# Causal mask inside the score matmul, second norm on ScalarE, router with stationary weights

## The diff under test

- The four stacks of queries and of keys get 128 rows instead of 97. Rows 97 to 127 hold constants (powers of two), whose products over the contraction add a large negative number to S above the diagonal. The mask matmul of S is gone; S contracts over 128 rows, C still over 97. The constants are made at the start by GpSimd, replicated by ScalarE and sent into each stack once. Row 96 of the query stack is set to zero by a small transfer before each reuse.
- The second layer norm's scaling moves from VectorE to ScalarE; GpSimd makes its bias from the mean and the inverse deviation, and mean and variance are written straight into the rows.
- In the router the weights (padded to 32 columns) are stationary and the tokens stream. The logits, with experts on partitions, are copied by ScalarE and turned back by a TensorE transpose one unit later.
- The loads of expert weights come in pieces of half the size, and the first ones are spread over eight steps instead of four.

The core of the diff:

```diff
-MASKED = -1e30
+Q_MASK = tuple(2.0 ** e for e in (116, 90, 64, 38, 12))
+K_MASK = tuple(-(2.0 ** e) for e in (-93, -67, -41, -15, 11))
...
-        def load_w1(eng, e, q):
-
-            eng.dma_start(raw[q][:, 0:KC * F].rearrange("p (k f) -> p k f", k=KC),
-                          W1[bass.ds(e, 1)].rearrange("a (k p) f -> p (a k) f", p=P)).then_inc(d_raw[q], 16)
-
-        def load_w2(eng, e, q):
-
-            eng.dma_start(raw[q][:, KC * F:].rearrange("p (c d) -> p c d", c=FC),
-                          W2[bass.ds(e, 1)].rearrange("a (c p) d -> p (a c) d", p=P)).then_inc(d_raw[q], 16)
+        def load_w1(eng, e, q, k):
+
+            eng.dma_start(raw[q][:, k * F:(k + 1) * F],
+                          W1[bass.ds(e, 1), k * P:(k + 1) * P].rearrange("a p f -> p (a f)")).then_inc(d_raw[q], 16)
+
+        def load_w2(eng, e, q, k):
+
+            c0 = k * FC // KC
+            eng.dma_start(raw[q][:, (KC + k) * F:(KC + k + 1) * F].rearrange("p (c d) -> p c d", c=FC // KC),
+                          W2[bass.ds(e, 1), c0 * P:(c0 + FC // KC) * P].rearrange("a (c p) d -> p (a c) d", p=P)
+                          ).then_inc(d_raw[q], 16)
...
+        kmask8, qmask8 = (t[KS_ROWS:, :, :].rearrange("p a b -> p (a b)").bitcast(BF16) for t in (x2t, xn2))
...
-            sp.wait_ge(v_ones, 1)
-            for i in range(RING):
-                sp.dma_start(ks[i][KS_ROWS:KS_ROWS + 1, :, :], onesb[0:H * GT // P, :]).then_inc(d_ones, 16)
...
+            def fixed_rows(i):
+
+                for stack, rows_of, more in ((ks[i], kmask8, 1), (qs[i], qmask8, 2)):
+                    sp.wait_ge(a_mask, more)
+                    sp.dma_start(stack[KS_ROWS:, :, :].rearrange("p h t -> p (h t)").rearrange(
+                                     "p (a c) -> p a c", c=MASKS * S),
+                                 rows_of.unsqueeze(1).to_broadcast([P - KS_ROWS, H * GT // S // MASKS, MASKS * S])
+                                 ).then_inc(d_fixed[i], 16)
+
+            fixed_rows(0)
+            fixed_rows(1)
...
+                    if g.off >= RING:
+                        sp.dma_start(qs[g.slot][KS_ROWS:KS_ROWS + 1, :, :], qmask[0:H * GT // P, :]).then_inc(d_zero[g.slot], 16)
...
+                if 1 <= i < RING - 1:
+                    fixed_rows(i + 1)
...
-                if BLANKS < i <= BLANKS + 4:
-                    e, half = divmod(i - BLANKS - 1, 2)
-                    load_half[half](sp, e, e)
+                if BLANKS < i <= BLANKS + 4 * KC:
+                    e, quarter = divmod(i - BLANKS - 1, 2 * KC)
+                    load_half[quarter // KC](sp, e, e, quarter % KC)
...
+            def mask_rows():
+
+
+                per, at = len(Q_MASK), KS_ROWS + 1
+                pool.memset(kmask[:, :], K_MASK[-1]).then_inc(p_kmask, 1)
+                pool.memset(qmask[:, :], Q_MASK[-1]).then_inc(p_qmask, 1)
+                for n, c in enumerate(range(per - 1, -1, -1)):
+                    pool.wait_ge(p_kmask, n + 1)
+                    pool.affine_select(out=kmask[:, :], in_=kmask[:, :], compare_op=ALU.is_ge,
+                                       fill=K_MASK[c - 1] if c else 0.0, base=per * at - c - 1, pattern=[[1, S]],
+                                       channel_multiplier=-per).then_inc(p_kmask, 1)
+                pool.wait_ge(p_kmask, per + 1)
+                pool.affine_select(out=kmask[:, :], in_=kmask[:, :], compare_op=ALU.is_ge, fill=1.0, base=-at,
+                                   pattern=[[0, S]], channel_multiplier=1).then_inc(p_kmask, 1)
+                for n, c in enumerate(range(per - 1, -1, -1)):
+                    pool.wait_ge(p_qmask, n + 1)
+                    pool.affine_select(out=qmask[:, :], in_=qmask[:, :], compare_op=ALU.is_ge,
+                                       fill=Q_MASK[c - 1] if c else 0.0, base=per * at - c, pattern=[[1, S]],
+                                       channel_multiplier=-per).then_inc(p_qmask, 1)
+                pool.wait_ge(p_qmask, per + 1)
+                pool.affine_select(out=qmask[:, :], in_=qmask[:, :], compare_op=ALU.is_ge, fill=0.0,
+                                   base=per - 1 - per * at, pattern=[[-1, S]], channel_multiplier=per
+                                   ).then_inc(p_qmask, 1)
...
+            mask_rows()
...
-                        pool.tensor_tensor(mv2[:, :, 1], ve2[:, :], halfneg[:, 0:GB], ALU.pow).then_inc(p_rs2, 1)
+                        if g.off == 0:
+                            pool.wait_ge(v_minus, 1)
+                        pool.tensor_tensor(mm2[:, :], h[:, GB * g.off:GB * (g.off + 1), D + 1], minus[:, 0:GB], ALU.mult
+                                           ).then_inc(p_mm2, 1)
+                        pool.tensor_tensor(h[:, GB * g.off:GB * (g.off + 1), D + 2], ve2[:, :], halfneg[:, 0:GB], ALU.pow
+                                           ).then_inc(p_rs2, 1)
+                        wait(pool, p_rs2, g.times(1, 1))
+                        wait(pool, p_mm2, g.times(1, 1))
+                        pool.tensor_tensor(mr2[:, :], mm2[:, :], h[:, GB * g.off:GB * (g.off + 1), D + 2], ALU.mult
+                                           ).then_inc(p_mr2, 1)
...
+            def spread_rows():
+
+                for dst, src, done in ((kmask8, kmask, p_kmask), (qmask8, qmask, p_qmask)):
+                    act.wait_ge(done, len(Q_MASK) + 2)
+                    act.activation(dst.rearrange("p (a t) -> p a t", t=S),
+                                   src[KS_ROWS:, :].unsqueeze(1).to_broadcast([P - KS_ROWS, MASKS, S]), ACT.Copy
+                                   ).then_inc(a_mask, 1)
...
+                def second_norm(g):
+
+                    wait(act, p_mr2, g.times(1, 1))
+                    wait(act, pe_x2T, g.times(1))
+                    if g.off == 0:
+                        for ring in d_fixed:
+                            act.wait_ge(ring, 32)
+                    for b in range(GB):
+                        row = h[:, GB * g.off + b, :]
+                        last = act.activation(xn2[:, b, :], row[:, 0:D], ACT.Identity, bias=mr2[:, b:b + 1],
+                                              scale=row[:, D + 2:D + 3])
+                    last.then_inc(a_xn2, 1)
...
+                if i == 0:
+                    spread_rows()
                 scores(0)
...
                 values(g4, 1)
+                if g5 and not final(g5):
+                    second_norm(g5)
...
+                if g5:
+                    wait(act, pe_lg, g5.times(1, 1))
+                    act.activation(lgs[:, :], logit_bank(g5)[0:GB * 32, 0:S], ACT.Copy).then_inc(a_lg, 1)
...
+                if g4 and final(g4):
+                    second_norm(g4)
...
-                        pe.matmul(dst[:, :], identb[:, :], maskb[:, :, :], start=True, stop=False)
                         for j in range(4):
                             hh = (u % QUADS) * 4 + j
                             last = pe.matmul(dst[:, j * S:(j + 1) * S],
-                                             qs[g.slot][0:KS_ROWS, hh, b * S:(b + 1) * S],
-                                             ks[g.slot][0:KS_ROWS, hh, b * S:(b + 1) * S],
-                                             start=False, stop=(j == 3))
+                                             qs[g.slot][:, hh, b * S:(b + 1) * S],
+                                             ks[g.slot][:, hh, b * S:(b + 1) * S], start=True, stop=True)
...
-                                             ks[g.slot][:, hh, b * S:(b + 1) * S],
-                                             qs[g.slot][:, hh, b * S:(b + 1) * S], start=True, stop=True)
+                                             ks[g.slot][0:KS_ROWS + 1, hh, b * S:(b + 1) * S],
+                                             qs[g.slot][0:KS_ROWS + 1, hh, b * S:(b + 1) * S], start=True, stop=True)
...
-                        for b in range(GB):
-                            for k in range(KC):
-                                last = pe.matmul(logit_bank(g)[:, b * E:(b + 1) * E], x2t[:, k, b * S:(b + 1) * S],
-                                                 wgs[:, k, :], start=(k == 0), stop=(k == KC - 1))
+                        for k in range(KC):
+                            for b in range(GB):
+                                last = pe.matmul(logit_bank(g)[32 * b:32 * b + 32, 0:S], wgs[:, k, :],
+                                                 x2t[:, k, b * S:(b + 1) * S], start=(k == 0), stop=(k == KC - 1))
                         last.then_inc(pe_lg, 1)
+                    if g and s == 7:
+                        wait(pe, a_lg, g.times(1, 1))
+                        pe.transpose(logit_bank(g)[:, 0:GB * 32], lgs[:, :], identf[0:GB * 32, 0:GB * 32]
+                                     ).then_inc(pe_lgT, 1)
...
-                def second_norm(g):
-
-                    if g:
-                        wait(dve, p_rs2, g.times(1, 1))
-
-                        dve.tensor_copy(h[:, bass.ds(g.times(GB), GB), D + 1:D + 3], mv2[:, :, :])
```

(125 more changed lines are left out.)

11 lines of the change are left out of this document (4 added, 7 removed).

## The computation

```python
def _L0_attn_ref(X, q_proj, k_proj, v_proj, o_proj):
    q = jnp.einsum('hkd,bsd->bhsk', q_w, X)
    k = jnp.einsum('hkd,bsd->bhsk', k_w, X)
    v = jnp.einsum('hkd,bsd->bhsk', v_w, X)
    scores = jnp.einsum('bhqk,bhsk->bhqs', q, k) * scale
    causal = jnp.tril(jnp.ones((S, S), dtype=bool))
    scores = jnp.where(causal, scores, jnp.asarray(-jnp.inf, dtype=scores.dtype))
    attn = jax.nn.softmax(scores, axis=-1)
    attn_out = jnp.einsum('bhqs,bhsk->bhqk', attn, v)
    return jnp.einsum('hdv,bhsv->bsd', o_w, attn_out)
...
def _L0_ffn_ref(x, wg, W1, b1, W2, b2):
    logits = xf @ wg
    scores = jax.nn.softmax(logits, axis=-1)
    top1 = jnp.argmax(scores, axis=-1)
    combine_w = jnp.take_along_axis(scores, top1[:, None], axis=1)[:, 0]
    oh = jax.nn.one_hot(top1, E, dtype=jnp.int32)
    rank = jnp.take_along_axis(jnp.cumsum(oh, axis=0), top1[:, None], axis=1)[:, 0] - 1
    valid = rank < capacity
...
    h = jax.nn.gelu(jnp.einsum('ecd,edf->ecf', eb, W1) + b1[:, None, :], approximate=False)
    y = jnp.einsum('ecf,efd->ecd', h, W2) + b2[:, None, :]
...
    out_flat = jnp.where(valid[:, None], gathered, 0.0) * combine_w[:, None]
...
h = _L0_tok_ref(L0_tok_weight, x)
h = h + _L0_attn_ref(_layernorm(h, axis=-1), L0_attn_q_proj, L0_attn_k_proj, L0_attn_v_proj, L0_attn_o_proj)
h = h + _L0_ffn_ref(_layernorm(h, axis=-1), L0_ffn_wg, L0_ffn_W1, L0_ffn_b1, L0_ffn_W2, L0_ffn_b2)
```

## Baseline

| what | value |
|---|---|
| time, median of 3 | 621.98 us (621.16 to 622.57) |
| the profiled execution's own time | 621.5 us |
| its span | 619.6 us |
| TensorE matmul busy, whole span | 581.8 us (94%) |
| VectorE, ScalarE, GpSimd busy, whole span | 68%, 56%, 42% |
| 20 to 40 us: TensorE busy, granted clock, DMA share | 13.18 of 20 us, 0.84, 0.90 |
| 40 to 60 us: the same | 17.04 of 20 us, 0.82, 0.75 |
| 180 to 220 us: TensorE, VectorE, ScalarE, GpSimd busy | 40.00, 35.67, 22.64, 23.18 of 40 us |
| 180 to 220 us: granted clock, DMA share | 1.00, 0.67 |
| 310 to 330 us: TensorE, VectorE busy | 17.98, 12.13 of 20 us |
| 380 to 600 us: TensorE busy | 220.00 of 220 us |

### Profiler output for the unedited kernel

One profiled execution on the slowest core, in us unless ns is written; L12 is line 12 of the kernel. 1 busy time (PEld: TensorE's weight loads), 2 busy tenths in 40 slices (PEclk: granted clock), 3 DMA queues, 4 the chain that ended last, 5 costly groups with the idle time before them and its releaser, 6 DMA issues.

```text
span 619.6 us, 14358 instructions
## 1 busy us (share of the span) xinstructions
PE 581.8 (94%) x5357; PEld 498.1 (80%) x5357; DVE 418.6 (68%) x1073; ACT 346.2 (56%) x708; POOL 258.5 (42%) x316
## 2 busy tenths in 40 slices
PE   5878999999999999999998899999999999999991
PEld 3557677877787777787665499999999999999990
DVE  7335678988898888888766656575756565656521
ACT  2314555565555556555462386767676767676720
POOL 5536777765566665555563300303030303030303
PEclk9977999999999999999999999999999999999996
DMA  4687876756777644556111350333332333320101
GB/s 125 162 270 211 268 238 211 237 164 207 244 243 222 199 147 129 155 163 224 36 37 69 96 164 1 106 111 106 113 114 103 108 107 102 112 80 2 34 1 32
DMA packets 42821, 84.39 MB, mean 136 GB/s; under 512 B 6846, under 2 KB 33011, under 8 KB 39104
## 3 DMA queue, kind: packets, MB, share of 16 engines
q1 hardware_dynamic: 35840, 70.66, 36.5%
q0 software_dynamic: 6144, 12.67, 6.7%
q10 hardware_dynamic: 768, 0.13, 0.1%
HBM read 52.64 MB, written 31.74 MB: 136 GB/s over the span
## 4 chain that ended last, share of the span: by engine, by line
PE 83%; DVE 7%; DMA 4%; issue 2%; POOL 2%; ACT 1%; POOLq 0%; SPq 0%; ACTq 0%; DVEq 0%
PE M L602 14%; PE M L1192 9%; PE S L1175 9%; PE PV L1192 9%; PE C L1175 9%; PE PV L752 6%; PE S L631 6%; PE C L648 4%; PE S L634 4%; PE M L554 3%; PE M L617 2%; PE M L711 2%; PE C L1142 2%; DMA ks<-k_parts 2%; PE M L1130 1%
## 5 line engine op out<-in xcount | busy, mean ns | idle before, releaser
L1053 POOL DMA_INDIRECT out_dram<-ys,xs x48 | 50.7, 1057 | 212.3 <-DVE ys L1244 202.6
L432 POOL TENSOR_SCALAR_AFFINE_SELECT pt<-pt 128x512 f32<-128x512 f32 x128 | 81.4, 637 | 81.3 <-ACT pt L473 80.3
L473 ACT ACTIVATE pt<-C 128x512 f32<-128x512 f32 x128 | 76.4, 597 | 65.5 <-PE C L648 63.4
L832 DVE TENSOR_REDUCE mx<-S 128x4 f32<-128x512 f32 x128 | 86.6, 681 | 7.7 <-PE S L634 7.2
L1257 DVE TENSOR_TENSOR hl<-gl,hh 128x324 fp32r<-128x324 f32 x128 | 63.4, 496 | 37.3 <-ACT hh L1093 37.0
L1093 ACT ACTIVATE hh<-gl 128x324 fp32r<-128x324 f32 x128 | 59.2, 469 | 0.0
L631 PE MATMUL S<-maskb,identb 128*128 128x512 bf16 x128 | 51.2, 400 | 7.3 <-DMA ks<-k_parts 6.2
L752 PE MATMUL PV<-pt,va 128*32 128x128 f32 x1024 | 54.1, 285 | 0.9 <-ACT os L480 0.8
L634 PEld LDWEIGHTS S<-ks,qs 96*128 96x128 bf16 x512 | 40.8, 99 | 16.2 <-issue 1.8
L634 PE MATMUL S<-ks,qs 96*128 96x128 bf16 x512 | 51.1, 223 | 0.0
L648 PE MATMUL C<-qs,ks 97*128 97x128 bf16 x512 | 50.3, 220 | 0.1
(11 more groups left out here) (165 smaller groups left out, 1702.8 us busy)
## 6 DMA issues: line engine op xcount, KB each, us to landing
w_raw<-in_L_ffn_W_dram SPq DMA_DIRECT2D x16, 1024.0 KB, 9.0
qs<-q_parts SPq DMA_DIRECT2D x48, 256.0 KB, 4.2
ks<-k_parts SPq DMA_DIRECT2D x48, 256.0 KB, 5.2
q_parts<-qp SPq DMA_DIRECT2D x16, 384.0 KB, 2.5
k_parts<-kp SPq DMA_DIRECT2D x16, 384.0 KB, 2.7
rows_of_slots<-w_raw SPq DMA_DIRECT2D x6, 877.5 KB, 8.3
xs<-rows_of_slots SPq DMA_DIRECT2D x7, 658.1 KB
out_dram<-h SPq DMA_DIRECT2D x16, 256.0 KB, 5.3
```

Of the source, the lines that this page charges most:

```text
L432: pool.affine_select(out=buf[:, :, :], in_=buf[:, :, :], compare_op=ALU.is_ge, fill=0.0, base=0, pattern=[[0, 4], [1, S]], channel_multipl ...
L473: act.activation(pt[u % 4][:, :, :], bC[u % 2][:, :].rearrange("p (j t) -> p j t", j=4), ACT.Exp, scale=SCALE).then_inc(a_exp, 1)
L832: dve.tensor_reduce(mx[g.slot][:, 4 * (u % QUADS):4 * (u % QUADS) + 4, u // QUADS], bS[u % 2][:, :].rearrange("p (j t) -> p j t", j=4), AX ...
```

## On the chip

The kernel now needs 2.4% less time.

The changed kernel took 607.31 us (median; 606.05 to 608.56), the kernel before 621.57 us beside it: a ratio of 0.9761, 95% interval 0.9737 to 0.9784. It is faster by 2.4%, 14.3 us. The profiled execution took 608.49 us, with a span of 606.7 us.

A forecast was written before the change was run, and what follows sets the result against it. TensorE was taken to bound the attention phase, with VectorE next at 89% busy. The sum 29 + 6 - 8 - 5 - 1 = 21 us gave 601 us; the prediction was 602 us, range 594 to 611.

The forecast's parts named there:

- the tail's cost: After the last group's steady steps: the dependent chain gets longer, costing 1 us.
- the mask matmul's saving: TensorE's attention stream: each mask matmul removed saves 0.23 us, 128 of them 29 us.
- VectorE's relief: Attention step: VectorE loses a copy and two normalisations, 2.4 us a step; only keeps it from becoming the limit.
- The router's saving: Router on TensorE: 0.85 us a step falls to 0.45 us with the transpose back, 6 us over 16 groups.
- New waits in the steady step: Attention step: later logits, VectorE's routing order and an earlier query projection add about 0.5 us a step, 8 us.
- The start: Before the steady part: GpSimd mask operations, ScalarE copies and 256 KB transfers lengthen it by 5 us.

## Afterwards

### Why the prediction was right in its direction and off in its size

The forecast was 602 us (its sum came to 601), 20 us faster, within 594 to 611 us; the kernel took 607.31 us, 14.3 us faster. Direction and range held. Two terms of its sum, a saving and a cost, hardly existed, the tail's cost was too small, and the largest term, the mask matmul's saving, was counted over too much of the run. That VectorE has to be relieved for this saving to come was named, but not priced.

**The main cause.** The mask matmul no longer holds TensorE's stream, and the second norm no longer holds VectorE: the gain comes from these two together, and neither has it alone. TensorE bounded the steady part with a step of 18.24 us, and VectorE, busy 89%, was right behind it. Without the constant rows and their preparation (so with S unmasked where the mask matmul is out), the four combinations are:

| | norm on VectorE, old router | norm on ScalarE, new router |
|---|---|---|
| mask matmul in | 622 us, step 18.24 us | 623.94 us, step 18.2 us |
| mask matmul out | 613.63 us, step 17.6 us | 603.05 us, step 16.46 us |

The mask matmul taken out alone brought 9 us, the norm's move (with the new router) alone nothing (ratio 1.0011, 0.9986 to 1.0036), both together 19 us. The way back up to 607.31 us is the constant rows' preparation, 4.3 us (5.0 us between the two profiled executions). The kernels of the right-hand column also have the changed weight loads, which were not tried apart; from the first expert matmul to the end it is 261.6 us with and without them. In the kernel as changed, putting only the second norm back on VectorE cost 11.3 us (618.56 us), and putting only the router back cost nothing (607.22 us).

**The mask matmul's price** was read as the distance of two starts, 0.23 us, and not as its listed 0.39 us. That was right: eight of them are 1.8 us, and the step fell by 1.78 us. That S contracts over 128 rows instead of 96 cost nothing: the step is 16.46 us with either. What was wrong was to count 128 of them, 29 us. The 78 between the query projection of group 6 and the value projection of group 15, the last, gave 17.1 us. The 38 ahead of them brought 4.8 us where the preparation was left out, and the preparation took 6.6 us; the tail, with 12 less, was longer by 2.3 us. Start and tail together came out 4.1 us longer than before, and this is where most of the distance to the forecast lies.

**VectorE's relief** was called a thing that only keeps VectorE from becoming the limit when the step shrinks. The runs bear that out, and give it its price: with the mask matmul out and the norm on VectorE the step was 17.6 us, so of 1.8 us saved on TensorE only 0.64 us reached the step, and the other 1.14 us came with the norm's move (in the kernel as changed, the norm put back alone made the step 17.8 us). The prediction gave this condition no price. In that run VectorE was busy for 16.2 us of the 17.6 us: its program runs in order, and inside the step it also waited, for 0.87 us, for a key part of ScalarE's. About 1 us of the 2.4 us that the norm took of VectorE was itself a wait: its copy of 128x4 elements lasted 1.14 us next to a GpSimd instruction and 0.16 us at its shortest.

The Trainium skill, page Perfetto Trace Analysis, section Identifying the Most-Contended Engine, says to optimise the engine with the highest occupancy first, and to judge TensorE's headroom by its share of the peak arithmetic (not worked out here) and its weight loads, not by its busy matmuls. Before the change, occupancy and weight loads pointed the wrong way: VectorE was at 89%, the weight loads at 31.85 of 40 us, 80%, and yet 12% less work on VectorE (31.53 against 35.67 of 40 us) changed nothing while the mask matmul was there. Here the chain of waits named the limit, and the measurement decides.

**The router's saving**, 6 us, did not exist. Where the eight old matmuls held the stream for 0.85 us, the new ones hold it for 0.56 us and the transpose for 0.20 us, and the four transposes right behind the router take 0.59 us instead of 0.49 us. With the old router the step was 16.45 us against 16.46 us.

**New waits in the steady step**, 8 us, hardly existed either. From 140 us on the chain of the changed kernel is all TensorE over a step; the logits arrive 0.2 us after VectorE could take them, and the low part of the turned tokens is ready in time. Only the two steps ahead of that, with 16.9 and 17.1 us, hold about 1 us of waits together. These two terms of the sum, plus 6 and minus 8 us, nearly cancelled, and that is luck.

**The start** was priced at 5 us. Taking the preparation away brought group 6 forward by 6.6 us, of which 4.3 us were left at the end. 2.9 us of it is there at the second group's query projection. This is the chain that the prediction named: the fourteen dependent operations hold GpSimd from 10.5 to 15.6 us, ahead of the second group's work; the two copies on ScalarE are not in the chain of waits. For the rest, the transfers of constant rows run in stretches with the DMA engines busy at 0.98 and 0.92 (40 to 60 and 60 to 80 us; before 0.75 and 0.77, without the preparation 0.82 and 0.69), and TensorE stood still for 1.6 us ahead of the first scores of group 2, at 64.55 us, which it does not do without the preparation. From 67.3 to 74.1 us the granted clock was then at the lower level, 1.2 GHz, while without the preparation it was 1.00 all over 60 to 80 us. That the transfers are the cause, and what part of the loss goes by way of the clock, was argued from the traces and not tried apart: with idle matmuls in the places of the removed ones the clock rose from 0.83 to 0.91 over 60 to 80 us and group 6 still came 0.8 us later, but these matmuls take time of their own. Besides, the start had less to give than was counted: without preparation group 6 came 4.8 us earlier than before the change, for 38 matmuls that were worth 8.5 us in the stream.

**The tail** was priced at 1 us longer and was 2.3 us longer. The granted clock was 0.91 over 290 to 310 us where it had been 1.00. Idle matmuls in the freed places brought the clock back to 1.00 there and shortened the tail by 1.6 us in one profile, but the kernel's time was 608.14 us, so this is not shown to be worth anything by itself.

### What to carry to other kernels

Before pricing work taken off the limiting engine, read how much the next engine has left in the same step, and ask what each half of a change does without the other; here a 9 us part and a part worth nothing made 19 us together. The next engine's busy time understates what it needs: 16.2 us of work held a step of 17.6 us. Count the saving only over the stretch whose chain of waits is that engine: the 50 mask matmuls of start and tail, 11 us in the stream, brought 4.8 us in the start at best and nothing that was seen in the tail, and the preparation put into the start took more than that.

### What the runs showed of the hardware

VectorE's copy of four elements a row ahead of the second norm, 1.14 us in the kernel before, is no costly copy. The timeline of the kernel before with the mask matmul out shows it start 0.04 us behind GpSimd's subtraction and end with it; the shortest of the sixteen copies in the kernel before took 0.158 us. The timeline of the two engines:

```profile
168.44 1.17 POOL L442 TENSOR_TENSOR kp<-kr,kp 128x512 bf16<-128x512 f32 x1 [0.38 <-ACT kp L492]
168.48 1.15 DVE L863 COPY h<-mv 128x4 f32<-128x4 f32 x1
```

The Trainium skill, page SBUF — State Buffer, section SBUF: two separate sides, says that GpSimd and certain VectorE instructions take one pair of ports by an exclusive lock for the whole instruction, and the later one waits. The trace agrees with it. In the changed kernel the same thing moved elsewhere: a VectorE product of two small tiles, 0.18 us before, lasts as long as the select that GpSimd began just ahead of it. The changed kernel's timeline, GpSimd and then VectorE:

```profile
162.38 0.64 POOL L478 TENSOR_SCALAR_AFFINE_SELECT pt<-pt 128x512 f32<-128x512 f32 x1 [0.79 <-ACT pt L536]
```

```profile
162.43 0.62 DVE L1034 TENSOR_TENSOR pm<-pl,oh 128x16 f32<-128x16 f32 x1
```

The operations that the change adds on GpSimd are two products of 128x2 elements. They took 0.19 and 0.20 us, where the prediction had about 0.7 us for each; that is what the power of the same size takes, 0.72 us, which was there before.
